# Metaformer layer on eight cores: the output sum as an accumulating DMA, more buffers, new orders of steps

## What was changed

The output sum y of tiles 0 to 28 becomes an accumulating DMA from prod to acc that GpSimd issues, on the same queue as the pairs. acc gets 6 buffers and prod 4, and the waits follow. FOUR_ON_DVE shrinks from eight tiles to three, so the first four experts of the fourth group move from VectorE to ScalarE and GpSimd (sum3) in tiles 20, 21, 22, 23, 25, 27 and 29, and the other way in tiles 26 and 30. The orders of the steps change in all phases and on all engines; only those of the phase of slots 15 to 33 are shown.

```diff
-SUMMED_BY_DMA = dict(pairs=29, ysum=0, y=0)
-PR = 3
+SUMMED_BY_DMA = dict(pairs=29, ysum=0, y=29)
+AR = 6
+PR = 4
...
-FOUR_ON_DVE = (20, 21, 22, 23, 25, 27, 29, 31)
+FOUR_ON_DVE = (26, 30, 31,)
...
     "main": dict(
-        pe=("qt experts.0.0 x1t experts.0.1 experts.1.0 q x2t mixp experts.1.1 experts.2.0 ket o sub2 rout ctx "
-            "experts.2.1 kt experts.3.0 cturn experts.3.1 prepare cv"),
-        act=("qtc hi1 kexp prod.0 e2p hi2 lo2 qexp prepare ke shrink prod.1 nmean rlog rexp cn prod.2 cnt e2 prod3 prod.3"),
-        pool=("qn prepare xn1 xn2 gb gc pairs ysum rlo1 gate sum3 y gap"),
-        dve=("prepare x2.0 x2.1 x2.2 x2.3 st1.0 weigh.0.0 st1.1 weigh.0.1 st2.0 weigh.0.2 lo1 weigh.0.3 finish.0 weigh.1.0 "
-            "qmax mix weigh.1.1 r2 qsub weigh.1.2 lo2 weigh.1.3 weigh.2.0 st2.1 qsum st3.0 qr st3.1 top weigh.2.1 csum "
-            "weigh.2.2 rk topi weigh.2.3 weigh.3.0 bound weigh.3.1 oh weigh.3.2 weigh.3.3 finish.1 cm"),
+        pe=("experts.0.0 mixp qt experts.0.1 experts.1.0 q x2t experts.1.1 ket experts.2.0 o rout ctx prepare experts.2.1 "
+            "kt experts.3.0 cturn experts.3.1 sub2 x1t cv"),
+        act=("lo2 qtc kexp prod.0 hi2 e2p qexp ke prod.1 shrink hi1 rlog nmean rexp cn prod.2 prepare cnt prod3 prod.3 e2"),
+        pool=("prepare qn xn2 xn1 ysum sum3 y gb rlo1 gc gap pairs gate"),
+        dve=("x2.0 x2.1 x2.2 lo1 x2.3 weigh.0.0 st1.0 weigh.0.1 st2.0 weigh.0.2 st1.1 weigh.0.3 weigh.1.0 mix finish.0 "
+            "qmax weigh.1.1 prepare qsub lo2 weigh.1.2 st2.1 qsum weigh.1.3 weigh.2.0 st3.0 st3.1 top r2 weigh.2.1 csum "
+            "rk weigh.2.2 qr weigh.2.3 topi finish.1 weigh.3.0 bound weigh.3.1 weigh.3.2 oh weigh.3.3 cm"),
     ),
...
-        acc = sb("acc", [P, 4, T * P])
+        acc = sb("acc", [P, AR, T * P])
...
                 if m not in FOUR_ON_DVE:
                     wait_sum(pool, "ysum", m)
-                    at_least(pool, y_out[m % 4], 16 * (m // 4))
-                    gp.tensor_tensor(acc[:, m % 4, tile_of(T - 1)], prod[:, m % PR, 0, tile_of(T)], x2[:, m % X2, tile_of(T - 1)], ALU.add)\
+                    at_least(pool, y_out[m % AR], 16 * (m // AR))
+                    gp.tensor_tensor(acc[:, m % AR, tile_of(T - 1)], prod[:, m % PR, 0, tile_of(T)], x2[:, m % X2, tile_of(T - 1)], ALU.add)\
...
             def sum_output(m):
@@ -897,9 +897,9 @@
                 wait_sum(pool, "ysum", m)
                 if summed_by_dma("y", m):
                     wait_sum(pool, "y", m - 2)
-                    gp.dma_start(acc[:, m % 4, :], prod[:, m % PR, 0, 0:T * P], accum_op=ALU.add).then_inc(y_in[m % 2], 16)
-                    return
-                gp.tensor_tensor(acc[:, m % 4, :], acc[:, m % 4, :], prod[:, m % PR, 0, 0:T * P], ALU.add).then_inc(S["y"], 1)
+                    gp.dma_start(acc[:, m % AR, :], prod[:, m % PR, 0, 0:T * P], accum_op=ALU.add).then_inc(y_in[m % 2], 16)
+                    return
+                gp.tensor_tensor(acc[:, m % AR, :], acc[:, m % AR, :], prod[:, m % PR, 0, 0:T * P], ALU.add).then_inc(S["y"], 1)
...
                 if e == 0:
                     dve.wait_ge(S["gate"], m + 1)
                     if t == 0:
-                        at_least(dve, y_out[m % 4], 16 * (m // 4))
+                        at_least(dve, y_out[m % AR], 16 * (m // AR))
                     dve.wait_ge(S["expv"], m * T + t + 1)
                 else:
                     dve.wait_ge(S["acc"], accs_before(m) + t * HALF + e)
-                a = acc[:, m % 4, tile_of(t)]
+                a = acc[:, m % AR, tile_of(t)]
```

More of the change, by code:

```diff
@@ L77 @@
     "boot": dict(
[L78 to L81, removed]
+        pe=("kt prepare x1t"),
+        act=("rlog nmean rexp hi1 prepare"),
+        pool=("xn1 prepare"),
+        dve=("st1.0 bound st1.1 lo1 prepare"),
     ),
     "fill": dict(
-        pe=("prepare cv cturn mixp ket kt x1t ctx"),
-        act=("prepare kexp ke nmean rlog cnt cn shrink hi1 rexp"),
-        pool=("xn1 prepare"),
@@ L87 @@
-        dve=("rk st1.0 st1.1 mix prepare bound lo1 csum cm"),
+        pe=("mixp prepare cv cturn ket kt x1t ctx"),
+        act=("shrink prepare kexp rlog nmean ke rexp cnt hi1 cn"),
+        pool=("prepare xn1"),
+        dve=("cm st1.0 st1.1 prepare bound lo1 mix csum rk"),
     ),
     "r8": dict(
[L90 to L93, removed]
+        pe=("mixp q prepare cturn kt ket x1t cv ctx"),
@@ L94 @@
+        act=("kexp shrink rlog cn ke rexp cnt prepare nmean hi1"),
+        pool=("prepare xn1"),
+        dve=("mix cm st1.0 st1.1 prepare rk bound qmax qsub csum lo1"),
     ),
     "r9": dict(
-        pe=("cturn ket prepare mixp cv kt x1t q ctx"),
-        act=("cn shrink kexp qexp nmean rlog hi1 rexp ke cnt prepare"),
+        pe=("ket cturn mixp cv prepare kt x1t q ctx"),
+        act=("kexp qexp shrink nmean cnt rlog rexp hi1 ke prepare cn"),
         pool=("prepare xn1"),
-        dve=("st1.0 rk st1.1 prepare qmax bound qsub cm lo1 qsum csum mix qr"),
+        dve=("rk st1.0 st1.1 prepare bound qmax lo1 qsub qsum mix csum cm qr"),
@@ L100 @@
     ),
     "r10": dict(
-        pe=("q x1t ket kt ctx qt cturn prepare mixp cv"),
-        act=("shrink kexp hi1 ke rlog qexp rexp nmean cn cnt qtc prepare"),
+        pe=("x1t q kt ket qt ctx prepare mixp cturn cv"),
+        act=("kexp shrink hi1 ke nmean rlog prepare qexp rexp qtc cn cnt"),
         pool=("xn1 qn prepare"),
-        dve=("st1.0 lo1 st1.1 qmax mix bound csum rk qsum cm qr qsub prepare"),
+        dve=("prepare st1.0 qmax st1.1 lo1 bound csum rk qsum qsub qr mix cm"),
     ),
@@ L107 @@
     "r11": dict(
[L108 to L111, removed]
+        pe=("x1t kt q mixp prepare ket cv o ctx cturn qt"),
+        act=("prepare shrink cnt qexp hi1 kexp ke rlog rexp cn nmean qtc"),
+        pool=("xn1 qn prepare"),
+        dve=("cm st1.0 lo1 qmax mix qsum st1.1 bound qr st3.0 rk st3.1 qsub prepare csum"),
@@ L112 @@
     ),
     "r12": dict(
-        pe=("q mixp cv cturn qt ket x1t o kt ctx prepare"),
-        act=("kexp qexp shrink qtc ke prepare cn hi1 nmean rlog cnt rexp"),
+        pe=("cturn q qt ket x1t prepare o mixp cv kt ctx"),
+        act=("kexp shrink qexp prepare hi1 cnt ke cn qtc rlog nmean rexp"),
         pool=("prepare qn xn1"),
-        dve=("rk st1.0 x2.0 x2.1 qmax x2.2 x2.3 prepare st1.1 st2.0 qsum st2.1 qr mix lo1 st3.0 st3.1 qsub cm bound csum "
-            ""),
+        dve=("prepare cm st1.0 x2.0 x2.1 x2.2 qmax x2.3 st1.1 st2.0 qsum mix st2.1 qr lo1 rk st3.0 st3.1 bound qsub csum"),
@@ L119 @@
     ),
     "r13": dict(
-        pe=("qt q mixp kt x1t prepare cturn x2t o cv ket sub2 rout ctx"),
-        act=("qexp kexp qtc shrink hi1 cn hi2 lo2 cnt ke rlog nmean e2 prepare rexp"),
+        pe=("kt prepare qt cv q o sub2 ket x2t rout ctx cturn mixp x1t"),
+        act=("kexp qtc qexp hi1 shrink hi2 cnt ke cn rlog prepare e2 rexp nmean lo2"),
         pool=("qn xn1 xn2 rlo1 gap prepare"),
-        dve=("st1.0 x2.0 qmax x2.1 x2.2 rk x2.3 qsum st2.0 bound st1.1 st2.1 lo1 lo2 st3.0 st3.1 top qr cm topi qsub "
-            "prepare oh mix csum"),
+        dve=("x2.0 x2.1 x2.2 x2.3 cm st1.0 st2.0 qsum rk bound lo1 st1.1 qmax st2.1 lo2 qr st3.0 st3.1 top qsub topi mix "
+            "csum prepare oh"),
@@ L126 @@
     ),
     "r14": dict(
[L128 to L132, removed]
+        pe=("prepare q sub2 cv qt cturn kt o x2t ket rout mixp x1t ctx"),
+        act=("e2p prepare qexp qtc cn kexp hi2 hi1 cnt ke rlog e2 lo2 shrink rexp nmean"),
@@ L133 @@
+        pool=("qn xn2 gb xn1 gap gc gate prepare rlo1"),
+        dve=("x2.0 st1.0 x2.1 x2.2 x2.3 qsum st2.0 st1.1 qmax st2.1 bound st3.0 lo1 cm rk lo2 r2 qr st3.1 top qsub topi "
+            "csum mix prepare oh"),
     ),
     "main": dict(
-        pe=("qt experts.0.0 x1t experts.0.1 experts.1.0 q x2t mixp experts.1.1 experts.2.0 ket o sub2 rout ctx "
-            "experts.2.1 kt experts.3.0 cturn experts.3.1 prepare cv"),
-        act=("qtc hi1 kexp prod.0 e2p hi2 lo2 qexp prepare ke shrink prod.1 nmean rlog rexp cn prod.2 cnt e2 prod3 prod.3"),
@@ L142 @@
     ),
     "drain": dict(
[L144 to L150, removed]
+        pe=("experts.0.0 qt experts.0.1 mixp experts.1.0 prepare q ket x2t experts.1.1 experts.2.0 sub2 ctx o experts.2.1 "
+            "rout cturn experts.3.0 experts.3.1 cv"),
@@ new lines @@
+        act=("qtc kexp prod.0 ke prepare hi2 qexp prod.1 shrink e2p lo2 cn prod.2 cnt prod3 rlog nmean rexp prod.3 e2"),
+        pool=("qn xn2 pairs ysum gb gc sum3 y gate gap prepare"),
+        dve=("lo2 weigh.0.0 x2.0 x2.1 weigh.0.1 x2.2 x2.3 weigh.0.2 weigh.0.3 st2.0 weigh.1.0 qmax mix qsub weigh.1.1 "
+            "weigh.1.2 qsum weigh.1.3 weigh.2.0 qr st2.1 csum rk r2 weigh.2.1 st3.0 weigh.2.2 st3.1 finish.0 weigh.2.3 "
+            "prepare finish.1 top weigh.3.0 weigh.3.1 weigh.3.2 topi weigh.3.3 oh cm"),
@@ L151 @@
     ),
     "tail": dict(
-        pe=("experts.0.0 experts.0.1 experts.1.0 x2t experts.1.1 experts.2.0 sub2 prepare experts.2.1 o experts.3.0 rout "
```

(20 more changed lines are left out.)

## The program it belongs to

```python
# x: (32, 64, 64, 128) float32; n = 4096 tokens of an image, 4 heads of 32
q, k, v = split(ln(x) @ w_qkv)
q = softmax(q, axis=channels of a head) / sqrt(32)
k = softmax(k, axis=tokens)
context = einsum('bnhd,bnhe->bhde', k, v / n)
x = x + layernorm((context applied to q) @ w_out + b_out) * ln_scale
t = layernorm(x)
p = softmax(t @ router_w + router_b)           # 8 experts
top_p, top_i = top_k(p, 2); top_p /= sum(top_p)
y = sum over the two of top_p * (t @ expert_w[top_i] + expert_b[top_i])
return x + y
```

## Baseline

| what | before |
|---|---|
| median of 3 runs | 427.79 us |
| the profiled execution | 429.1 us |
| its span on the slowest core (all cores 424.2 to 427.2) | 427.2 us |
| TensorE busy | 391.5 us (92%) |
| VectorE busy | 377.3 us (88%) |
| ScalarE busy | 338.9 us (79%) |
| GpSimd busy | 333.9 us (78%) |
| DMA queue of GpSimd (q0) | 18.22 MB, 22.9% of 16 engines |
| DMA queue of SyncE (q1) | 22.76 MB, 21.8% of 16 engines |

### Profiler output for the unedited kernel

One profiled execution on the slowest core, in us unless ns is written; L12 is line 12 of the kernel. 1 busy time (PEld: TensorE's weight loads), 2 busy tenths in 40 slices (PEclk: granted clock), 3 DMA queues, 4 the chain that ended last, 5 costly groups with the idle time before them and its releaser, 6 DMA issues. The chain is left out here.

```text
span 427.2 us, 10796 instructions; the slowest of 8 cores (424.2 to 427.2 us)
## 1 busy us (share of the span) xinstructions
PE 391.5 (92%) x2649; PEld 250.8 (59%) x2649; DVE 377.3 (88%) x1479; ACT 338.9 (79%) x1074; POOL 333.9 (78%) x592
## 2 busy tenths in 40 slices
PE   4998797699999999999999999999999999989881
PEld 4676576666666666666666666666665555544330
DVE  3369797999999999999999999999899999979874
ACT  3356854579899998999988999999987888887972
POOL 6457545756999899899998999997578877777785
PEclk8599998999999999999999999999999999999997
DMA  6522112225545656476676555455334334334602
GB/s 159 100 58 71 50 47 49 53 52 100 103 100 125 117 122 129 114 139 137 137 137 136 137 114 111 84 103 136 77 72 89 78 83 92 88 74 106 141 28 74
DMA packets 37249, 41.86 MB, mean 98 GB/s; under 512 B 22851, under 2 KB 24643, under 8 KB 37188
## 3 DMA queue, kind: packets, MB, share of 16 engines
q0 software_dynamic: 4944, 18.22, 22.9%
q1 hardware_dynamic: 32100, 22.76, 21.8%
q10 hardware_dynamic: 144, 0.20, 0.2%
HBM read 9.31 MB, written 8.39 MB: 41 GB/s over the span
## 5 line engine op out<-in xcount | busy, mean ns | idle before, releaser
L708 ACT ACTIVATE prod<-px,gate 128x128 f32<-128x128 f32 x512 | 148.3, 393 | 14.4 <-PE px L563 13.3
L1129 DVE SCALAR_TENSOR_TENSOR acc<-px,gate,acc 128x128 f32<-128x128 f32 x312 | 106.1, 340 | 2.4
L561 PE MATMUL px<-we_h,x2h 128*128 128x512 f16 x256 | 96.8, 378 | 6.7 <-DVE acc L1129 3.1
L563 PE MATMUL px<-we_h,x2l 128*128 128x512 f16 x256 | 96.9, 379 | 0.0
L562 PE MATMUL px<-we_l,x2h 128*128 128x512 f16 x256 | 96.9, 378 | 0.0
L807 POOL TENSOR_SCALAR xn<-xa,nmean,rs 128x128 f32<-128x128 f32 x128 | 55.4, 443 | 21.3 <-ACT rs L662 21.3
L882 POOL TENSOR_TENSOR prod<-prod 128x640 f32<-128x640 f32 (+1 forms) x31 | 56.2, 1813 | 0.0
L831 POOL TENSOR_SCALAR xn<-x,nmean,rs 128x128 f32<-128x128 f32 x128 | 55.2, 440 | 0.2 <-ACT rs L662 0.2
L515 PE MATMUL pq<-mix,qt 128*128 128x256 f32 x224 | 54.3, 385 | 0.0
L561 PEld LDWEIGHTS px<-we_h,x2h 128*128 128x128 f16 x256 | 24.8, 97 | 46.1 <-issue 37.1
L1129 DVE SCALAR_TENSOR_TENSOR acc<-px,gate,x 128x128 f32<-128x128 f32 x104 | 35.9, 345 | 10.3 <-PE px L563 9.6
(11 more groups left out here) (172 smaller groups left out, 994.2 us busy)
## 6 DMA issues: line engine op xcount, KB each, us to landing
prod<-prod POOLq DMA_DIRECT2D x23, 640.0 KB, 5.6
xa<-in_x SPq DMA_DIRECT2D x32, 256.0 KB, 2.9
out<-acc SPq DMA_DIRECT2D x31, 256.0 KB, 2.4
prod<-prod POOLq DMA_DIRECT2D x6, 512.0 KB, 5.1
prod<-in_L_ffn_expert_w SPq DMA_DIRECT2D x1, 512.0 KB
x1s<-rows SPq DMA_TRANSPOSE x20, 3.5
out<-acc SPq DMA_DIRECT2D x2, 128.0 KB, 1.8
wq<-in_L_conv_w_qkv ACTq DMA_DIRECT2D x1, 192.0 KB, 3.7
```

The lines of the kernel that those rows point to most:

```text
L561: mm(bank, hi, we_h[:, w], start=True, stop=False)
L563: mm(bank, lo, we_h[:, w], start=False, stop=True).then_inc(S["exps" if half else "expv"], 1)
L708: last = af(prod[:, m % PR, e, tile_of(t)], unit_bank(m, 2 * t + 1)[:, e * P:(e + 1) * P], ACT.Copy, scale=gate[:, m % 2, t, HALF + e:HALF ...
L1129: v.scalar_tensor_tensor(out=a, in0=unit_bank(m, 2 * t)[:, e * P:(e + 1) * P], scalar=gate[:, m % 2, t, e:e + 1], in1=x2[:, m % X2, tile_o ...
```

## Expected

The prediction took TensorE and VectorE together to pace the kernel between 100 and 300 us, with holes in the engines after that. It summed 427.8 - 2.5 - 1.3 = 424 us, with a range of 417.5 to 430.5 us.

## On the chip

Slower: a run takes 3.3% more time than it did.

The changed kernel is slower: 442.35 and 442.56 us in two runs, 1.033 times the kernel before (95% interval 1.0288 to 1.0372), whose median in the same comparison is 428.36 us. The median of all four runs is 446.86 us; in two of them one die ran at a lower granted clock, and these are left out. The profiled execution took 442.35 us, with a span of 440.5 us. Its cores lie within 4.3 us of each other, at clocks of 0.967 to 0.982.

The account below looks back on a forecast made before the run.

Parts of the forecast that it names:

- the new orders: Small waits of the experts' matmuls, 14.3 us between 100 and 300 us: new step orders take 1 to 2 us of them.
- The forecast's one sentence on a latency: Output sum by DMA: results come later, 5.6 us to land for 640 KB; six output and four product buffers should hide it.
- The strongest rival named in the prediction: Added 256 KB transfers delay pairs; ScalarE lacks product buffers, TensorE stops 0.3 us in 17 tiles: about 433 us; slower overall 0.24.
- 8.7 us less ... I count little for it: GpSimd: 29 additions (36.8 us) become 29 issues (28.1 us); engine has slack nearly everywhere, so little gain counted.
- a third to a half of the 6.8 us back, 2 to 3 us: After 300 us, VectorE paces with TensorE; the shorter tile list takes 6.8 us off VectorE, 2 to 3 us gained.
- the terms of the sum: Whole kernel: 427.8 us less 2.5 for VectorE's shorter list and 1.3 for the new orders, giving 424 us.

## Afterwards

### Why the prediction was wrong

The forecast was 424.0 us and faster; the kernel takes 442.4 us and is slower by 3.3%.

**The main cause of the outcome.** In the phase of slots 15 to 33 GpSimd's new order issues the accumulating DMA of the pairs (four products of a tile folded to two) near the end of a slot, and its first sum of the next slot, ysum, reads the result. GpSimd works strictly in its order, so the landing (7.0 us in the median, 7.4 us in this phase) became part of its slot: 7.45 us from issue to ysum, 4.85 us from ysum to the next issue, a slot of 12.3 us instead of 11.3 to 11.5. With the pairs issued four short steps earlier and nothing else changed, the kernel took 424.3 us, 1.1% faster than before; with the late order kept and the transfer halved (one product left out), it took 424.5 us. GpSimd's idle time ahead of ysum fell from 30.3 us over the kernel to 0.6 and 5.3 us. The two undo the ring from either side, and each gives back the 18 us.

**Step that failed: the new orders, counted as a gain of 1 to 2 us and as nothing else.** The changed order of GpSimd cost 18 us (442.4 us, and 424.3 us with the one step moved). The wait that it brought, of GpSimd for the pairs, stood in the forecast at nothing and without a reason. The forecast's one sentence on a latency, that six output buffers and four of products should hide it, spoke of the added transfer of the output sum, and there it held: that transfer lands in 3.3 us, and in the trace only SyncE's stores wait for it, no compute engine. For the pairs the same buffers were no help. Buffers hide a latency only if the engine that reads the result has other work until it lands. GpSimd runs in order, and what stands between the issue and the read in its new order was gate, qn, xn2 and xn1 (the gates and three normalising steps), 5.7 us from the start of the issue (217.33 us) to the end of xn1 (223.06 us). The old order had the pairs directly ahead of the ysum of the tile before, so that their result was read 12.0 us after the issue.

What would have shown it stood in the diff (in GpSimd's order pairs last but one, ysum right behind xn1) and in the old trace. With 4.85 us from ysum to the next issue, a landing of more than 11.0 - 4.85 = 6.15 us makes the ring longer than the 11.0 us that the slot takes once the ring is undone. The 5.6 us that the table of DMA issues gives would just have fitted; but that is a median, and the longest landing of the pairs in the old trace is 7.2 us. Nor had GpSimd the slack for it: it was busy 36.60 of 40 us in the middle of the kernel, which leaves about 1 us in a slot of 11.3 us, and the wait was 1.7 us.

The fit in the Trainium skill ("DMA: Bandwidth & Descriptors", section "Anatomy of one DMA — SWDGE (gpsimd) path"), 2.0 us plus bytes over 436e3, makes an estimate of 3.5 us for 655,360 bytes; the trace of the changed kernel has 5.0 to 7.6 us for this accumulating transfer from SBUF to SBUF, so the measurement decides, and who goes by that estimate sees no danger here.

**The strongest rival named in the prediction** was that the added transfers share the queue and delay the pairs until ScalarE has no free buffer of products: 433 us. Right in that late sums are the danger, wrong in what and where. With the output sum back on GpSimd and the new orders kept, the pairs still landed in 6.6 us and the kernel took 439.2 us, so the added transfer is not the cause; it adds 3 us to a ring that exists without it. In the old orders the added transfer changed nothing (1.0012 times the kernel before). And what waits is GpSimd itself, not ScalarE.

**GpSimd: "8.7 us less ... I count little for it".** The conclusion held. In the kernel before with the DMA and the buffers alone, GpSimd's busy time fell by 10.9 us (333.9 to 323.0) and the time did not change (1.0012, 0.9996 to 1.0029). On GpSimd's path the issue saves far less than the busy time says, since 0.54 us of idle time stand ahead of it: from the end of the addition ahead of it to the start of the next step are 1.16 us with the issue (226.85 to 228.01 us in the changed kernel) and 1.36 us with the addition (225.43 to 226.79 us in the changed kernel with the output sum back on GpSimd), 0.2 us less in a slot.

The Trainium skill ("Perfetto Trace Analysis", section "DMA Instruction — SWDGE (GPSIMD)") says that the record of a DMA instruction that GpSimd issues ends when the descriptors are generated and not when the data has moved. The trace agrees: records of 0.81 to 1.19 us, landings of 5.0 to 7.6 us. The row of the instruction thus never shows the latency; the table of DMA issues does.

**VectorE's list: "a third to a half of the 6.8 us back, 2 to 3 us".** Measured 3.4 us (with the pairs issued earlier, 427.67 us with the old list of eight tiles and 424.3 us with the short one): the mechanism was right, and the size is half of the 6.8 us, a little above the 2 to 3 us.

**New orders, with the ring taken out.** Together with the DMA and the buffers they gave 0.25% (427.67 us, 0.9975 times the kernel before, 0.9962 to 0.9988), about 1 us, the lower end of "a further 1 to 2 us".

So the terms of the sum describe the kernel with the ring undone, which took 424.3 us. That this is so near to the forecast of 424.0 us is in part luck: the kernel before took 429.1 us in that comparison and not 427.8, and the gain was 4.8 us for 3.8 forecast. The outcome was set by a term that the sum lacked.

**What stays open.** Why the pairs land in 6.6 to 7.1 us (medians) in the new orders and in 5.5 us with GpSimd's orders as before. In the changed kernel SyncE issues the transposes at 217.35 us, at the moment of the pairs (217.33), and the store and the load behind them within 2 us; before, they began at 217.69 us for pairs issued at 214.12. Within the changed kernel the same transfer of 640 KB lands in 6.9 to 7.6 us where the transposes are issued with it (the pairs at 118.42 to 302.76 us), and in 5.0 to 5.4 us late in the kernel, where there are none (339.34 to 368.66 us). That the transfers share the DMA engines is the likely reason, but it is not shown: no run moved one of SyncE's transfers alone.

### What to carry to other kernels

Before an order of steps is changed, write down for each DMA that an in-order engine both issues and consumes the work that stands between the issue and the read, and compare it with the landing time in the table of DMA issues; if it is less, landing plus the steps from the read to the next issue is a lower bound of the loop, and no number of buffers helps while the order stays. Compare with the longest landing of the old trace and not only with the median (7.2 and 5.6 us here). If every engine shows holes at once at full clock, look in one slot for the instruction with idle time ahead of it and add up the ring; if the sum is the slot, that ring is the suspect, and shortening one link of it is the test (12.3 us became 11.0 by either link here). And an order of one engine can't be put back alone as a test: orders of all engines fit one another, and a mixed set can make a ring of its own; move one step, or shorten one transfer.

### What the runs showed of the hardware

- Behind a DMA issue the records of GpSimd's next steps get longer and overlap. qn takes 1047 ns in the kernel before and its record 1650 ns in the changed kernel, where it follows the issue of the pairs, but from the start of qn to the start of the next step are 1.04 us in both (220.19 to 221.23, and 218.13 to 219.17). So GpSimd's pace is the same, and means (1365 ns for qn, 742 instead of 440 ns for a normalising step) are no measure of it; go by start times. But the result does come later. TensorE, which stood idle for qn, starts right at the end of the long record (218.13 + 1.65 = 219.78 us) and not 1.05 us after its start:

```profile
219.84 0.66 PE L427 MATMUL t<-ident,qn 128*128 128x128 f32 x4 [1.29 <-POOL qn L821]
```

So for an engine that waits, the end of the record counts: 0.6 us later than 1.05 us after the start. With GpSimd's orders put back the record of qn is 1.34 us, and there too TensorE starts at its end (217.93 + 1.34 = 219.27 us, and 219.33 us).

- Ahead of the issue of the output sum GpSimd idles 0.54 us in each slot of this phase. In place of an addition of 1.27 us the issue therefore saves only 0.2 us from step to step.
- The landing of one and the same transfer of 640 KB went from 5.6 to 7.0 us in the median with the order of steps around it. Half of its bytes still took 5.0 us in the median, and up to 6.6.
